# Adding the causal mask of the row maximum on TensorE, and placing the maxima with constant selector matrices

**Profile.** How to read it: one execution, slowest core, us unless ns; L and a number is a source line. 1 busy time by engine, 2 the same in 40 slices (tenths; PEclk the granted TensorE clock), 3 DMA queues, 4 the chain that set the end, 5 groups by cost and what they waited for, 6 DMA issues and landing times.

```text
span 2744.7 us, 49993 instructions; the slowest of 8 cores (2697.2 to 2744.7 us)
## 1 busy us (share of the span) xinstructions
PE 2263.8 (82%) x11645; PEld 955.4 (35%) x11826; DVE 1705.0 (62%) x3170; ACT 1315.7 (48%) x2433; POOL 668.9 (24%) x1184
## 2 busy tenths in 40 slices
PE   2596887877798798789888888868898999999998
PEld 1254343333244233333332333312333333333343
DVE  4314575657675666777668887656676777777120
ACT  1021243424354455356554444535665667676743
POOL 3212242432322232122112211102212121212143
PEclk8898898998899899889998998868999999999999
DMA  9948375663653453244335764673424444443253
GB/s 213 168 63 146 107 171 106 127 145 88 136 122 80 107 102 87 78 116 87 82 76 160 176 157 123 119 246 89 107 91 112 107 116 109 115 110 97 78 152 93
DMA packets 280206, 326.85 MB, mean 119 GB/s; under 512 B 88240, under 2 KB 245120, under 8 KB 273920
## 3 DMA queue, kind: packets, MB, share of 16 engines
q1 hardware_dynamic: 156032, 187.40, 27.7%
q10 hardware_dynamic: 110592, 101.20, 15.6%
q0 software_dynamic: 13312, 35.03, 7.7%
HBM read 265.71 MB, written 75.89 MB: 124 GB/s over the span
## 4 chain that ended last, share of the span: by engine, by line
PE 49%; DMA 18%; DVE 12%; issue 9%; ACT 5%; POOL 5%; SPq 1%; ACTq 1%; DVEq 1%; POOLq 0%; another core or an unknown queue 0%
PE o_ps L1182 11%; PE s_ps L1089 9%; PE pb L1080 6%; PE m_ps L1104 6%; PE pb L1035 4%; DMA rb<-d_rd 4%; DVE mpart L1464 4%; PE pb L999 4%; PE pb L1058 3%; DMA d_rd<-drc 2%; PE pb L1016 2%; DMA d_dk<-dbf 2%; POOL dbf L899 2%; DMA xst<-x_seq 2%; POOL khat L902 2%
## 5 line engine op out<-in xcount | busy, mean ns | idle before, releaser
L1464 DVE TENSOR_REDUCE mpart<-m_ps 128x1 f32<-128x512 f32 (+1 forms) x1536 | 945.5, 652 | 388.8 <-PE m_ps L1104 382.6
L1104 PE MATMUL m_ps<-kring,qb 64*128 64x512 bf16 (+1 forms) x1728 | 561.6, 390 | 196.5 <-DVE mpart L1464 129.7
L1089 PE MATMUL s_ps<-qb,dring 64*128 64x512 bf16 (+3 forms) x1920 | 590.1, 367 | 34.4 <-ACT pt L1311 16.1
L1311 ACT ACTIVATE pt<-s_ps 128x512 bf16<-128x512 f32 (+1 forms) x672 | 396.4, 590 | 437.7 <-PE s_ps L1089 416.2
L1182 PE MATMUL o_ps<-pt,vring 128*65 128x512 bf16 (+3 forms) x1920 | 563.5, 377 | 45.8 <-POOL pt L915 23.1
L1313 ACT ACTIVATE pt<-s_ps 128x512 bf16<-128x512 f32 (+1 forms) x672 | 395.9, 589 | 87.7 <-PE s_ps L1089 85.1
L999 PE MATMUL pb<-xhat,wk_sb 128*128 128x512 bf16 x1005 | 278.6, 399 | 43.9 <-ACT kst L1252 18.5
L1089 PEld LDWEIGHTS s_ps<-qb,dring 64*128 64x128 bf16 x1920 | 138.7, 94 | 417.5 <-issue 396.7
L946 POOL TENSOR_TENSOR x<-part,x 128x512 f32<-128x512 f32 x128 | 162.9, 1274 | 491.1 <-ACT part L1281 481.2
L1035 PE MATMUL pb<-wv_sb,xhat 128*128 128x512 bf16 (+1 forms) x1299 | 274.3, 342 | 4.9 <-issue 1.2
L1080 PE MATMUL pb<-wf_sb,xnt 128*128 128x512 bf16 x978 | 256.8, 386 | 10.3 <-ACT xnt L1288 6.4
(11 more groups left out here) (95 smaller groups left out, 2005.0 us busy)
## 6 DMA issues: line engine op xcount, KB each, us to landing
xst<-x_seq SPq DMA_DIRECT2D x64, 512.0 KB, 7.0
xst<-wft SPq DMA_DIRECT2D x64, 512.0 KB, 5.5
vring<-d_v ACTq DMA_DIRECT2D x240, 130.0 KB, 2.7
kring<-d_k ACTq DMA_DIRECT2D x240, 128.0 KB, 2.9
dring<-d_dk ACTq DMA_DIRECT2D x240, 128.0 KB, 3.0
x<-x_seq SPq DMA_DIRECT2D x16, 1024.0 KB, 6.2
x<-fbias POOLq DMA_DIRECT2D x16, 1024.0 KB, 8.7
out_own<-x SPq DMA_DIRECT2D x15, 1024.0 KB, 4.6
```

Of the source, the lines that this page charges most:

```text
L1089: return t.matmul(s_ps[:, h, q0:512], dring[64 * h:64 * h + 64, x % ND, 128 * (c % 4):128 * (c % 4) + 128], qb[64 * h:64 * h + 64, a % NQ, ...
L1104: return t.matmul(m_ps[:, h, 0:width], qb[64 * h:64 * h + 64, a % NQ, 128 * s:128 * s + 128], kring[64 * h:64 * h + 64, x % NK, 0:width], ...
L1311: _inc(a_.activation(pt[:, k % NP, 0, q0:512], s_ps[:, 0, q0:512], AF.Exp), aE)
L1464: inst = v.tensor_reduce(mpart[:, 4 * h + s, p:p + 1], m_ps[:, h, 0:plain], AX.X, ALU.max)
```

**Starting point.**

| | value |
|---|---|
| runs, us | 2745.18, 2782.87, 2840.64 |
| profiled execution, us | 2746.28 |
| span of its slowest core, us | 2744.7 |
| spans of the eight cores, us | 2697.2 to 2744.7 |
| granted TensorE clock, slowest core | 0.917 of full speed |
| TensorE matmul busy | 2263.8 us, 82% |
| VectorE busy | 1705.0 us, 62% |
| ScalarE busy | 1315.7 us, 48% |
| GpSimd busy | 668.9 us, 24% |

**Reference program.**

```python
x = x + attn(_layernorm(x))          # W_Q, W_K, W_V block-triangular
scores = einsum('bhqd,bhkd->bhqk', Qh, Kh) / sqrt(dk)
scores = where(causal, scores, -1e30)
attn   = softmax(scores, axis=-1)    # needs a maximum per query row
out    = einsum('bhqk,bhkd->bhqd', attn, Vh)
x = x + einsum('bsi,oi->bso', layernorm(x), ternary_quantize(weight)) + bias
```

**Patch.** The mask is added on TensorE: after both heads' fills of a masked fill, two matmuls of the identity with the mask accumulate it into the last 256 columns of each head's `m_ps`. VectorE then takes one maximum over the whole width, and `mm` and the ninth column of `mpart` are gone. Semaphore `tM` of a masked fill is raised by the mask matmuls. The expansion of `dmx` to four column groups becomes a plain copy of 16x128, and the two selector matmuls of 512 columns become eight of 128 columns, each with its own constant selector.

```diff
+            def add_masks(f):
+                plain = sch.fills[f][3]
+                for h in (1, 0):
+                    _inc(t.matmul(m_ps[:, h, plain:plain + 256], ident[:], maskq[:], start=False, stop=True,
+                                  skip_group_check=True), tM)
...
                     for h in range(2):
-                        last = t.matmul(s_ps[:, h, :], selh[:, h, :], dmx[:].rearrange("r s q -> r (s q)"),
-                                        start=True, stop=True)
+                        for s in range(4):
+                            last = t.matmul(s_ps[:, h, 128 * s:128 * s + 128], selh[:, s, h, :], dmx[:],
+                                            start=True, stop=True)
                     _inc(last, tI)
...
-                    _inc(fill(f, 1), tM)
-                    _inc(fill(f, 0), tM)
+                    first = fill(f, 1)
+                    second = fill(f, 0)
+                    if sch.fills[f][4]:
+                        if f < sch.fill0[1]:
+                            t.wait_ge(sMask.sem, 48)
+                        add_masks(f)
+                    else:
+                        _inc(first, tM)
+                        _inc(second, tM)
...
+                    width = plain + (256 if masked else 0)
                     for i, h in enumerate((1, 0)):
                         v.wait_ge(tM.sem, 2 * f + 1 + i)
-                        if plain:
-                            inst = v.tensor_reduce(mpart[:, 4 * h + s, p:p + 1], m_ps[:, h, 0:plain], AX.X, ALU.max)
-                        if masked:
-                            settle()
-                            inst = v.tensor_tensor(mm[:, h, :], m_ps[:, h, plain:plain + 256], maskq[:], ALU.add)
-                        _inc(inst, vM)
-                    if masked:
-                        v.wait_ge(vM.sem, 2 * f + 2)
-                        chain(v.tensor_reduce(mpart[:, s:8:4, 8:9], mm[:], AX.X, ALU.max))
+                        _inc(v.tensor_reduce(mpart[:, 4 * h + s, p:p + 1], m_ps[:, h, 0:width], AX.X, ALU.max), vM)
...
-                    _inc(v.tensor_tensor(dmx[:], m_ps[:, 0, :].bitcast(BF16)[0:16, 0:128].unsqueeze(1).to_broadcast([16, 4, 128]),
-                                         sel[:].unsqueeze(2).to_broadcast([16, 4, 128]), ALU.mult), vD)
+                    _inc(v.tensor_copy(dmx[:], m_ps[:, 0, :].bitcast(BF16)[0:16, 0:128]), vD)
```

More of the change, by code:

```diff
@@ L564, in build_nc @@
     mask_d = din("maskq", [128, 256], BF16)
-    sel_d = din("sel", [16, 4])
-    selh_d = din("selh", [16, 256], BF16)
+    selh_d = din("selh", [16, 1024], BF16)
     flag_d = din("oflag", [128, 1])
@@ L595, in build_nc @@
     maskq = place("maskq_sb", [128, 256], BF16)
-    mm = place("mm", [128, 2, 256], BF16)
     oflag = place("oflag_sb", [128, 1], F32)
     mhalf = place("mhalf", [128, 1], F32)
-    mpart = place("mpart", [128, 8, 9], F32)
+    mpart = place("mpart", [128, 8, 8], F32)
     negm = place("negm", [128, 8], F32)
     hl = place("hl", [128, 2, 8], BF16)
-    sel = place("sel_sb", [16, 4], F32)
-    selh = place("selh_sb", [16, 2, 128], BF16)
+    selh = place("selh_sb", [16, 4, 2, 128], BF16)
     dsb = place("dsb", [128, 8], F32)
@@ L632, in build_nc @@
     pt = place("pt", [128, NP, 2, 512], BF16)
-    dmx = place("dmx", [16, 4, 128], BF16)
+    dmx = place("dmx", [16, 128], BF16)
     ou = place("ou", [128, 1024], F32)
@@ L753, in _ @@
                         _inc(sp.dma_start(oflag[:], flag_d), sMask, 16)
-                        _inc(sp.dma_start(sel[:], sel_d), sMask, 16)
-                        _inc(sp.dma_start(selh[:].rearrange("r h q -> r (h q)"), selh_d), sMask, 16)
+                        _inc(sp.dma_start(selh[:].rearrange("r s h q -> r (s h q)"), selh_d), sMask, 16)
                         _inc(sp.dma_start(gamt[:], lgam_d), sGam, 16)
@@ L1119, in _ @@
                     else:
-                        t.wait_ge(sMask.sem, 64)
+                        t.wait_ge(sMask.sem, 48)
                     for h in range(2):
-                        last = t.matmul(s_ps[:, h, :], selh[:, h, :], dmx[:].rearrange("r s q -> r (s q)"),
-                                        start=True, stop=True)
+                        for s in range(4):
+                            last = t.matmul(s_ps[:, h, 128 * s:128 * s + 128], selh[:, s, h, :], dmx[:],
+                                            start=True, stop=True)
                     _inc(last, tI)
@@ L1144, in _ @@
                         fill_waits(f)
-                        _inc(fill(f, 1), tM)
+                        first = fill(f, 1)
+                        if not sch.fills[f][4]:
+                            _inc(first, tM)
                     if c > 0:
@@ L1299, in _ @@
                         if k < 2:
-                            a_.wait_ge(sMask.sem, 64)
+                            a_.wait_ge(sMask.sem, 48)
                         inst = a_.activation(pt[:, k % NP, :, q0:q0 + 128], s_ps[:, :, q0:q0 + 128], AF.Exp,
@@ L1458, in _ @@
                     a, s, p, plain, masked = sch.fills[f]
-                    if f == 0:
-                        v.wait_ge(sMask.sem, 64)
+                    width = plain + (256 if masked else 0)
                     for i, h in enumerate((1, 0)):
                         v.wait_ge(tM.sem, 2 * f + 1 + i)
-                        if plain:
-                            inst = v.tensor_reduce(mpart[:, 4 * h + s, p:p + 1], m_ps[:, h, 0:plain], AX.X, ALU.max)
-                        if masked:
-                            settle()
-                            inst = v.tensor_tensor(mm[:, h, :], m_ps[:, h, plain:plain + 256], maskq[:], ALU.add)
-                        _inc(inst, vM)
-                    if masked:
-                        v.wait_ge(vM.sem, 2 * f + 2)
-                        chain(v.tensor_reduce(mpart[:, s:8:4, 8:9], mm[:], AX.X, ALU.max))
+                        _inc(v.tensor_reduce(mpart[:, 4 * h + s, p:p + 1], m_ps[:, h, 0:width], AX.X, ALU.max), vM)
                 elif kind == "MF":
@@ L1555, in _block_diag, with _select @@
     return out
+def _select():
+    m = np.zeros((16, 4, 2, 128), np.float32)
+    for r in range(16):
+        m[r, r % 4, (r % 8) // 4, :] = 1.0
+    return m.reshape(16, 1024).astype(BFNP)
 _NC_CACHE = {}
@@ L1582 @@
         ident=np.eye(128, dtype=BFNP),
-        sel=np.tile(np.eye(4, dtype=np.float32), (4, 1)),
-        selh=np.repeat(np.tile(np.repeat(np.eye(2), 4, axis=0), (2, 1)), 128, axis=1).astype(BFNP),
+        selh=_select(),
     )
```

**After the run.** Run time went down by 0.79%.

The changed kernel takes 2724.82 us (median of 20 runs) where the kernel before takes 2744.26 us (20 runs, now more than the three of the first table). The ratio is 0.9921, with a 95% interval of 0.9899 to 0.9944: faster by 0.79%, about 21.6 us.

The account below looks back on a forecast made before the run. The prediction took TensorE to bound the kernel. Mask matmuls, selectors and relief summed as +54 + 5 - 75 = about -15 us, from around 2775 us to 2760 us, with a range of 2705 to 2805 us.

Parts of the forecast that it names:

- The level: Time of the whole kernel before the change, from which the sum started: around 2775 us.
- Price of the mask matmuls: On TensorE at masked fills: 384 added matmuls of 256 columns at 0.14 us each, +54 us, counting nearly in full.
- Relief: TensorE's waits on VectorE that go as VectorE's work shrinks by about 170 us: about 75 us given back.
- part at block ends: TensorE's wait at block ends: 20 us less, with a reduction of 0.69 us less before each.
- the mask addition: TensorE's wait for a bank behind VectorE's mask addition, 41.8 us in the profile: 20 us of it goes.
- the backlog behind the maximum: TensorE's wait for a bank behind VectorE's maximum, 129.7 us in the profile: 35 us of it goes.
- Selectors: Selector matmuls on TensorE: same columns streamed in smaller pieces, -5 to +15 us, entered as +5 us.
- Later hand-over: At masked fills: VectorE gets the fill later by about two matmuls, as its first head no longer goes ahead; no separate price.
- The other side: In the attention stretches: VectorE's backlog, not TensorE, sets the pace; about 120 us of waits vanish, giving 2715 us.

**Why the prediction was nearly right in the difference, and wrong in its starting point and its terms.**

The forecast was a change of about -15 us, inside 2%. Measured were -0.79%, about -21.6 us: inside 2%, faster, and clear of the uncertainty. As an absolute time the forecast was 2760 us and the measurement 2724.8 us. The step that failed is the level from which the sum started: 2775 us, where the kernel before takes 2744.3 us. So the forecast of 2760 us lies above the kernel before, while the changed kernel is faster than it. Behind it, both large terms of the sum were mis-sized, and their errors cancelled.

**The main cause.** VectorE no longer reduces a separate masked tile. With a reduction of the same size (0.69 us) put back after each of the 192 masked fills, the kernel ran at 1.0051 of the time before instead of 0.9921, 35.5 us more, give or take 9. With it put back only at the ends of the 48 blocks it ran at 0.9997, 21 us more, give or take 8. There TensorE waits for a chain of small VectorE steps before it can transpose the maxima; the reduction was a link of that chain, and TensorE's wait for it fell from 34.0 to 15.6 us. Against this stands the price of the mask matmuls and of the later hand-over that they bring: without them the changed kernel ran at 0.9834, so relief is 45 us (give or take 13), price 24 us (give or take 14), gain 21 us.

A rival cause is the granted clock, which was 0.9200 before and 0.9288 after (mean of all cores, in the runs that the ratios go by). On about 2274 us of TensorE work that is some 21 us, an estimate, and so as much as the gain. But with the reduction put back everywhere the clock was 0.9263 and with it back at block ends 0.9279: next to 0.9288 this explains about 6 of the 35.5 us and 2 of the 21 (estimates by the same rule). The gain went with the reduction, while most of the higher clock stayed.

**The level.** The sum started "from around 2775 us". The median of the three early runs was 2782.87 us, but the profiled execution had taken 2746.28 us and the lowest run 2745.18; over 20 runs the kernel before has a median of 2744.26 us. Of the 35 us between forecast and measurement about 30 are this starting point. The profiled execution's own time was the better level, since every row of the sum came from it. The 2744 us with the forecast -15 us would have given about 2730.

**Price of the mask matmuls, forecast 54 us.** This is the first term that was mis-sized. It took 0.14 us each and held that work on TensorE "counts nearly in full". The trace shows 0.11 us for the next one in a row, 42 us for 384. And it doesn't count in full: leaving all out saved 24 us, and issuing all twice cost 14.5 us. With every mask matmul doubled, TensorE's mean busy time over the six cores with complete records rose by 25 us (2290.5 to 2315.3), not 42, and its idle time fell by 18 us (409.8 to 391.6). The granted clock was 0.936 instead of 0.929, which on 2290.5 us is about 17 us less, an estimate; 42 - 17 = 25 is what the busy time shows. So a part of added matmul work went into waits and a part was met by the higher clock. Why the clock was higher stays open. The Trainium skill, in "TensorE: Matmul & The Clock Gate", section "Back-to-back issue gap", gives N / 2.4 + 2.5 ns for the gap of single matmuls at full clock, an estimate of 109 ns for 256 columns; the 0.11 us of the trace agree.

**Relief, forecast 75 us of waits that go.** This is the second term, mis-sized the same way: 45 us. Its part at block ends was right, 20 us forecast and 21 us measured. The rest, 20 us for the mask addition and 35 us for the backlog behind the maximum, came out as about 24 us together: TensorE's waits for a PSUM bank (its wait before the next fill) fell from 158.9 to 147.2 us only, the mean of the eight cores. Most fills are not masked and their two maxima of 0.685 us were left as they were. Price and relief were both about 30 us too high, and the difference came out nearly right because the errors cancelled: that was luck.

**Selectors, forecast -5 to +15 us on TensorE.** Correct: the eight selector matmuls of 128 columns are busy for 31.4 us in all, the two of 512 were for 32.7. With the masked fills changed and selectors and expansion left as before, the kernel ran at 0.9911, so the selectors and the copy together are worth 3 us, give or take 12. The expansion of the maxima (`dmx`) is 0.47 us shorter, 48 times, and TensorE's wait for it was 12.1 us before and 10.3 after, the mean of the eight cores.

**Later hand-over.** The forecast said that a masked fill reaches VectorE later because the first head no longer goes ahead. It gave that no price. The wait at block ends shows one: with each head's mask right behind its fill it was 3.8 us instead of 15.6, so the late hand-over costs about 12 us of waits there. But that kernel ran at 0.9940, no faster than 0.9921, since TensorE was busy for longer in that order (2322.2 us instead of 2299.6). Of the two orders neither is better.

**The other side.** VectorE's backlog as the pace of attention, with 120 us of waits gone and 2715 us, did not happen: TensorE's idle time fell by 32 us, and the wait for a bank stayed the largest. Its 2715 us lie nearer to the measured 2724.8 only because of the level.

**What to carry to other kernels.**

Price VectorE work by where it stands, not by its sum: here 33 us of reductions at 48 block ends were worth 21 us, and the other 99 us of the same instruction about 15, each give or take 8. Where an engine is 85% busy, charge added work with less than its full time, and credit the relief of its partner with less than the waits listed; one run without the added work and one with it doubled bracket the charge. Take the level from the same execution as the rows. Compare busy and idle time between traces only over cores that have as many matmul records as weight loads, and waits as the mean of all cores: here one core against another showed TensorE's idle time falling by 66 us, and the cores with complete records showed 32.

**What the runs showed of the hardware that was not expected.**

A maximum over 128x512 bf16 in SBUF takes 688 ns and one over 128x512 f32 in PSUM 685 ns, so that this pair of type and memory makes no difference to it. The Trainium skill, "VectorE: DVE Perf Modes", section "The perf-mode tier table", has `tensor_reduce` at its plain rate for all types and both memories; these rows agree.

Matmuls of 64 rows that belong to different heads can start together, in the kernel after:

```profile
1510.41 0.28 PE L1085 MATMUL s_ps<-qb,dring 64*128 64x256 bf16 x1
1510.41 0.28 PE L1100 MATMUL m_ps<-kring,qb 64*128 64x256 bf16 x1
```

How much time a fill beside a score matmul of the other head saves by this was not measured: these two and the next two of 256 columns took 0.45 us up to the first mask matmul (1510.41 to 1510.86), about four times the 0.11 us of one. The mask matmuls, with 128 rows, started 0.11 us one after the other.

The granted clock (mean of all cores, in the runs that the ratios go by) was 0.920 in the kernel before, 0.929 in the changed one and 0.936 with the mask matmuls doubled, so more matmuls came with a higher share of the 2.4 GHz level. But it was also 0.9275 with no mask matmuls at all. These runs do not show what raised it. Nor do they split the remaining 10 us of relief (45 less 35.5), which is smaller than the uncertainty of the difference.
